# The second FFN of a macaron block: weights as the stationary operand and tokens streamed, from its third chunk on

## The edit

From its third chunk on (`TALL`, step 16) the second FFN is laid out as the first: for each of the chunk's tiles the weight tile is held still and the core's own 128 tokens are streamed, 12 matmuls of 128 columns per tile over gate and up. The chunk's transposes (`turn`) are gone, and the product writes straight into the PSUM bank that the split reads. The norm's factor can't be applied per partition in that layout, so the tokens are scaled once (`scaled_h`), turned (`turn_scaled_h`) and split again (`own_h_hi`, `own_h_lo`); the router's weights are spread over 128 columns and turned too (`own_comb`, `turn_own_weights`, `own_cb`). Steps 14 and 15 keep the old layout.

```diff
@@ -79,6 +79,8 @@
 
 
 N_F0, N_F1, N_A0, N_A1, N_O, N_F2 = range(6)
+
+TALL = STEPS_1 + 2
 NORMS = 6
 
 
@@ -260,6 +262,10 @@
         x_mid = xx[:, 0, :]
         sm, og = (xm["v"].rearrange("p k (a t) -> p a k t", a=2)[:, i] for i in range(2))
         out_sb = xm["k"][:, 0, :]
+        scaled_h = h[:, 0, :]
+        own_comb = power_t[:, 0:P]
+        own_cb = cb[:, 0:P]
+        own_h_hi, own_h_lo = h_hi[:, :, P:SEQ], h_lo[:, :, P:SEQ]
         z = out_sb
 
         G, U, T, Y = ([pb(f"{n}{i}") for i in range(2)] for n in "GUTY")
@@ -323,6 +329,8 @@
         g_done, u_done, sil_done, scaled_done, inter_done, turned, it_hi_done, it_lo_done, down_done = (
             sem(n) for n in ("g_done", "u_done", "sil_done", "scaled_done", "inter_done", "turned",
                              "it_hi_done", "it_lo_done", "down_done"))
+        scaled_h_done, scaled_h_turned, own_h_hi_done, own_h_lo_done = (
+            sem(n) for n in ("scaled_h_done", "scaled_h_turned", "own_h_hi_done", "own_h_lo_done"))
         ffn_added, rstd_halved = sem("ffn_added"), sem("rstd_halved")
 
         (ha_done, ha_pre, ha_first, xx_done, xx_pre_done, xm_done, xm_pre_done, xm_g_done, pre_scaled, g_scaled, ru_done,
@@ -355,7 +363,7 @@
 
         def inter_of(s):
 
-            if s < STEPS_1:
+            if s < STEPS_1 or s >= TALL:
                 return T[s % 2][:, 0:width(s)]
             return inter[:, s % NR, 0:width(s)]
 
@@ -421,9 +429,9 @@
                     by = by.rearrange("p (t n) -> p t n", n=SEQ)
                     weight = cb.unsqueeze(1).broadcast_to([P, len(PAIRS[s]), SEQ])
                 else:
-                    pool.wait_ge(comb_done, 1)
-                    by = by.rearrange("p (t e q) -> p t e q", e=E, q=EQ)
-                    weight = comb[:, 0, :].unsqueeze(1).unsqueeze(3).broadcast_to([P, n // P, E, EQ])
+                    pool.wait_ge(cb_done, 2)
+                    by = by.rearrange("p (t n) -> p t n", n=P)
+                    weight = own_cb.unsqueeze(1).broadcast_to([P, n // P, P])
                 nc.gpsimd.tensor_tensor(by, by, weight, ALU.mult).then_inc(scaled_done, 1)
 
             for s in range(LATE[0] + 1, STEPS_1 - 1):
@@ -567,7 +575,7 @@
             def it_high(s):
                 if s == LATE[0]:
                     act.wait_ge(first_scaled, 1)
-                elif s < STEPS_1:
+                elif s < STEPS_1 or s >= TALL:
                     act.wait_ge(inter_done, s + 1)
                 else:
                     act.wait_ge(turned, s - STEPS_1 + 1)
@@ -722,8 +730,14 @@
                     route(True)
                     sigmoid(True)
                 silu(s)
+                if s == STEPS_1:
+                    act.wait_ge(scaled_h_turned, 1)
+                    nc.scalar.copy(own_h_hi, by_k(half(Y[1], 0))).then_inc(own_h_hi_done, 1)
                 if s > STEPS_1:
                     it_high(s - 1)
+                if s == TALL - 1:
+                    act.wait_ge(cb_turned, 2)
+                    nc.scalar.copy(own_cb, Y[1][:, C:C + P]).then_inc(cb_done, 1)
             it_high(STEPS - 1)
 
         @block.vector
@@ -788,9 +802,7 @@
                 else:
                     dve.wait_ge(sil_done, s + 1)
                 dve.wait_ge(u_done, s + 1)
-                if s >= STEPS_1 + NR:
-                    dve.wait_ge(turned, s - STEPS_1 - NR + 1)
-                elif 2 <= s < STEPS_1:
+                if 2 <= s < STEPS_1 or s >= TALL:
                     dve.wait_ge(it_lo_done, s - 1)
                 if s == 1:
 
@@ -909,6 +921,9 @@
                 if again:
                     nc.vector.tensor_scalar(comb[:, 0, :], chosen[:, 0, :], g1[:, 1, 0:1], ROUTE_SCALE,
                                             ALU.mult, ALU.mult).then_inc(comb_done, 1)
+                    nc.vector.tensor_scalar(own_comb.rearrange("p (e q) -> p e q", q=EQ),
+                                            chosen[:, 0, :].unsqueeze(2).broadcast_to([P, E, EQ]), g1[:, 1, 0:1],
+                                            ROUTE_SCALE, ALU.mult, ALU.mult).then_inc(wide_done, 1)
                     return
                 dve.wait_ge(h_turned, 2)
                 for t in range(2):
@@ -1110,6 +1125,8 @@
             nc.vector.tensor_scalar(half_rstd[:], rstd[:, N_F2 % 2:N_F2 % 2 + 1], 0.5, None,
                                     ALU.mult).then_inc(rstd_halved, 1)
             h_low(True)
+            nc.vector.tensor_scalar(scaled_h, h[:, 1, :], rstd[:, N_F2 % 2:N_F2 % 2 + 1], None,
+                                    ALU.mult).then_inc(scaled_h_done, 1)
 
             nc.vector.tensor_tensor(z, half(T[0], 0), ln_w, ALU.mult).then_inc(z_step, 1)
             dve.wait_ge(z_step, 1)
@@ -1118,11 +1135,20 @@
                                            in1=x[:, OWN, :], op0=ALU.mult, op1=ALU.add).then_inc(att_added, 1)
             dve.wait_ge(att_added, 1)
 
-            def first_steps():
+            def own_h_low():
+                dve.wait_ge(own_h_hi_done, 1)
+                nc.vector.tensor_tensor(own_h_lo, by_k(half(Y[1], 0)), own_h_hi.bitcast(F32),
+                                        ALU.subtract).then_inc(own_h_lo_done, 1)
+
+            def first_step():
+                product(STEPS_1)
+                own_h_low()
+
+            def second_step():
                 product(STEPS_1 + 1)
                 it_low(STEPS_1)
 
-            route(True, lambda: None, lambda: None, lambda: product(STEPS_1), first_steps)
+            route(True, lambda: None, lambda: None, first_step, second_step)
             scale_here(STEPS_1 + 1)
             for s in range(STEPS_1 + 2, STEPS):
                 product(s)
@@ -1191,6 +1217,16 @@
                         wait_split(pe, piece_of(c, gu))
                         for k in range(K):
                             mm = three(out, hi[:, k], lo[:, k], h_hi[:, k, :], h_lo[:, k, :], k == 0, k == K - 1)
+                elif s >= TALL:
+
+                    c = s - STEPS_1
+                    pe.wait_ge(own_h_hi_done, 1)
+                    pe.wait_ge(own_h_lo_done, 1)
+                    for n in range(CHUNK[c]):
+                        out, cols = bank[s % 2][:, n * P:(n + 1) * P], slice(n * P, (n + 1) * P)
+                        hi, lo = (columns(part, c, gu)[:, :, cols] for part in (w_hi, w_lo))
+                        for k in range(K):
+                            mm = three(out, hi[:, k], lo[:, k], own_h_hi[:, k], own_h_lo[:, k], k == 0, k == K - 1)
                 else:
 
                     c = s - STEPS_1
@@ -1211,8 +1247,6 @@
                     pe.wait_ge(own_scaled, 1)
                 else:
                     pe.wait_ge(inter_done, s + 1)
-                if s >= STEPS_1 + 2:
-                    pe.wait_ge(it_lo_done, s - 1)
                 for t in range(width(s) // P):
                     mm = nc.tensor.transpose(T[s % 2][:, t * P:(t + 1) * P], inter[:, s % NR, t * P:(t + 1) * P], ident)
                 mm.then_inc(turned, 1)
@@ -1222,6 +1256,19 @@
                 for t in range(2):
                     mm = nc.tensor.transpose(T[1][:, t * P:(t + 1) * P], comb_wide[:, t, :], ident)
                 mm.then_inc(cb_turned, 1)
+
+            def turn_scaled_h():
+
+                pe.wait_ge(scaled_h_done, 1)
+                for k in range(K):
+                    mm = nc.tensor.transpose(by_k(half(Y[1], 0))[:, k, :], scaled_h[:, k * P:(k + 1) * P], ident)
+                mm.then_inc(scaled_h_turned, 1)
+
+            def turn_own_weights():
+
+                pe.wait_ge(wide_done, 3)
+                pe.wait_ge(own_h_lo_done, 1)
+                nc.tensor.transpose(Y[1][:, C:C + P], own_comb, ident).then_inc(cb_turned, 1)
 
             def down(s):
                 pe.wait_ge(it_lo_done, s + 1)
@@ -1432,10 +1479,14 @@
                     gate_up(s, 0)
                     gate_up(s, 1)
 
-                if s == STEPS_1 + 2:
+                if s == STEPS_1:
+                    turn_scaled_h()
+                if s == TALL:
                     down(s - 2)
-                if STEPS_1 <= s - 1 < STEPS:
+                if STEPS_1 <= s - 1 < TALL:
                     turn(s - 1)
+                if s == TALL:
+                    turn_own_weights()
                 if STEPS_1 < s - 2:
                     down(s - 2)
```

## What the kernel has to compute

```python
def _layernorm(x, axis=-1, eps=1e-05):
    m = jnp.mean(x, axis=axis, keepdims=True)
    v = jnp.var(x, axis=axis, keepdims=True)
    return (x - m) / jnp.sqrt(v + eps)
...
def _L0_ffn_ref(hidden_states, ...):
    topk_idx, topk_weight = _gate(hs, gate_weight, e_score_correction_bias)   # 6 of 16 experts, 2 of 4 groups
    comb = jnp.zeros((T, E), hs.dtype).at[jnp.arange(T)[:, None], topk_idx].add(topk_weight)
    out = jnp.zeros_like(hs)
    for e in range(E):
        g = hs @ gate_proj[e].T
        u = hs @ up_proj[e].T
        inter = jax.nn.silu(g) * u
        out = out + comb[:, e:e + 1] * (inter @ down_proj[e].T)
    y = out.reshape(b, s, h)
    sg = hidden_states @ shared_gate_w.T
    su = hidden_states @ shared_up_w.T
    shared_out = jax.nn.silu(sg) * su @ shared_down_w.T
    return y + shared_out
...
x = x + 0.5 * _L0_ffn_ref(_layernorm(x, axis=-1), ...)
x = x + _L0_attn_ref(_layernorm(x, axis=-1), ...)
x = x + 0.5 * _L0_ffn_ref(_layernorm(x, axis=-1), ...)
```

## Where the time went without the edit

| | before |
|---|---|
| time, median of 3 runs (us) | 127.47 (127.44 to 127.8) |
| the profiled execution's own time (us) | 127.42 |
| its span in the profile, slowest core (us) | 125.3 |
| TensorE matmul busy | 116.8 us, 93% of the span |
| VectorE, ScalarE, GpSimd busy (us) | 85.5, 66.6, 44.5 |
| TensorE busy from 101 to 122.7 us | 21.67 of 21.70 us, granted clock 1.00 |

### Profiler output for the unedited kernel

One profiled execution on the slowest core, in us unless ns is written; L12 is line 12 of the kernel. 1 busy time (PEld: TensorE's weight loads), 2 busy tenths in 40 slices (PEclk: granted clock), 3 DMA queues, 4 the chain that ended last, 5 costly groups with the idle time before them and its releaser, 6 DMA issues.

```text
span 125.3 us, 2365 instructions; the slowest of 8 cores (123.9 to 125.3 us)
## 1 busy us (share of the span) xinstructions
PE 116.8 (93%) x860; PEld 106.4 (85%) x860; DVE 85.5 (68%) x180; ACT 66.6 (53%) x124; POOL 44.5 (36%) x54
## 2 busy tenths in 40 slices
PE   5999999999999999998998996998899999999991
PEld 5889899999899999998987895675589888898990
DVE  0667899869786696658886999999377762440451
ACT  4466882596744864684675789805045323232320
POOL 4010000472516433444597367979000043033200
PEclk9999999999999999999999999999999999999999
DMA  3999997764688327992000000000000000000001
GB/s 90 198 256 265 318 326 191 186 173 160 165 285 240 103 59 203 260 347 98 5 0 0 0 0 5 3 0 3 0 0 0 5 0 0 0 0 0 5 0 42
DMA packets 4187, 12.50 MB, mean 100 GB/s; under 512 B 592, under 2 KB 1232, under 8 KB 4048
## 3 DMA queue, kind: packets, MB, share of 16 engines
q1 hardware_dynamic: 3888, 12.19, 33.8%
q10 hardware_dynamic: 288, 0.16, 0.4%
HBM read 12.22 MB, written 0.13 MB: 99 GB/s over the span
## 4 chain that ended last, share of the span: by engine, by line
PE 33%; issue 19%; DVE 15%; POOL 14%; DMA 8%; ACT 7%; SPq 1%; POOLq 0%; DVEq 0%
POOL sil L427 12%; DMA raw<-in_w 8%; PE G L1201 5%; PE U L1201 5%; PE Y L1136 4%; PE Y L1138 3%; PE Y L1137 3%; DVE w_lo L782 3%; PE G L1205 2%; PE U L1205 2%; DVE raw L1037 2%; PE T L1217 2%; ACT L506 2%; DVE turned_sb L833 2%; DVE stats L743 1%
## 5 line engine op out<-in xcount | busy, mean ns | idle before, releaser
L427 POOL TENSOR_TENSOR sil<-sil,cb 128x512 f32<-128x512 f32 (+1 forms) x11 | 16.6, 1517 | 37.2 <-ACT sil L561 22.2
L782 DVE TENSOR_TENSOR w_lo<-raw,w_hi 128x1024 fp32r<-128x1024 f32 (+2 forms) x21 | 22.9, 1102 | 0.9 <-ACT w_hi L553 0.8
L1136 PE MATMUL Y<-w_hi,turned_sb 128*128 128x256 f32 x75 | 21.9, 291 | 0.9 <-DVE w_lo L782 0.4
L1137 PE MATMUL Y<-w_hi,turned_sb 128*128 128x256 f32 x75 | 20.9, 279 | 0.0
L1138 PE MATMUL Y<-w_lo,turned_sb 128*128 128x256 f32 x75 | 20.9, 278 | 0.0
L553 ACT CAST w_hi<-raw 128x1024 fp32r<-128x1024 f32 (+2 forms) x20 | 19.1, 973 | 2.8 <-DMA raw<-in_w 2.8
L578 ACT CAST turned_sb<-T 128x512 fp32r<-128x512 f32 (+2 forms) x21 | 11.3, 539 | 10.5 <-PE T L1217 8.3
L1136 PEld LDWEIGHTS Y<-w_hi,turned_sb 128*128 128x128 f32 x75 | 14.1, 188 | 1.9 <-DVE turned_sb L833 1.0
L803 DVE TENSOR_TENSOR T<-sil,U 128x512 f32<-128x512 f32 (+1 forms) x14 | 8.9, 637 | 10.0 <-POOL sil L427 9.8
L427 POOL TENSOR_TENSOR sil<-sil,comb 128x512 f32<-128x512 f32 (+1 forms) x5 | 5.4, 1076 | 25.9 <-ACT sil L564 25.9
L561 ACT ACTIVATE sil<-G 128x512 f32<-128x512 f32 (+1 forms) x14 | 7.8, 555 | 12.7 <-PE G L1138 12.6
(11 more groups left out here) (203 smaller groups left out, 271.6 us busy)
## 6 DMA issues: line engine op xcount, KB each, us to landing
raw<-in_w SPq DMA_DIRECT2D x15, 512.0 KB, 5.1
aw<-in_aw SPq DMA_DIRECT2D x1, 1280.0 KB, 10.0
raw<-in_w SPq DMA_DIRECT2D x3, 384.0 KB, 7.1
raw<-in_w SPq DMA_DIRECT2D x3, 256.0 KB, 3.7
cst<-in_consts SPq DMA_DIRECT2D x1, 514.5 KB, 6.8
x<-in_x ACTq DMA_DIRECT2D x1, 128.0 KB, 3.4
x<-in_x SPq DMA_DIRECT2D x1, 128.0 KB, 3.2
power_t<-in_decay_rows SPq DMA_DIRECT2D x1, 128.0 KB, 6.7
```

Source lines behind the costliest of these rows:

```text
L427: nc.gpsimd.tensor_tensor(by, by, weight, ALU.mult).then_inc(scaled_done, 1)
L782: nc.vector.tensor_tensor(piece(w_lo, i), raw[:, i % RAW, 0:n], piece(w_hi, i).bitcast(F32), ALU.subtract).then_inc(lo_done, 1)
L1136: nc.tensor.matmul(out, m_h, w_h, start=first, stop=False)
L1137: nc.tensor.matmul(out, m_l, w_h, start=False, stop=False)
```

## A guess before measuring

TensorE was taken to bound the kernel in the second FFN. Slower pairs +10.7 to +12.2 us, transposes -2.0 and turns +0.35 gave 9 to 10.5 us more, likeliest 137.3 us, range 125.5 to 139.0 us.

## Measured

The kernel now needs 7.4% more time.

The kernel takes 136.99 us against 127.47 us before, 1.0737 of it (95% interval 1.0713 to 1.0761). The profiled execution took 136.79 us. One of the kernel's six executions took 150.94 us, with the four cores of one die at a mean granted clock of 0.82 to 0.83, and the ratio leaves it out.

A forecast was written before the change was run, and what follows sets the result against it.

The forecast's parts named there:

- the rival: Gate and up, second FFN: loads run behind one another faster, pairs cost 0.058 us, about 125.8 us; chance about 1 in 5.
- That TensorE bounds the stage: Second FFN: the chain of waits is an unbroken row of TensorE matmuls, so only its instruction stream's cost counts.
- The load's price: Gate and up, chunks three to seven: 0.108 to 0.115 us for each of 216 pairs, 10.7 to 12.2 us more.
- The f32 products of 128 columns: Clock-keeping products, starting some 0.115 us apart, taken to agree with the estimated 108 ns per 128-column load.
- The saving of the transposes: Chunks three to seven, second FFN: 18 tiles' transposes of 0.11 us removed, about 2.0 us less, all on the chain.
- The turns added: Three added turns of 128 columns cost about 0.35 us.
- The still slower case: Gate and up: short fp32r products run like f32, two passes of 0.115 us each, near 162 us; chance 1 in 10.

## Afterwards

### Why the prediction was right

**The main cause is the weight load in front of each short product.** Gate and up were cut from streams of 512 columns into streams of 128, each behind a load of a 128-column weight tile. Such a load keeps TensorE for 0.112 us, about twice the 0.058 us in which 128 columns stream. The 216 pairs (a load and its product) take 24.3 us where these products took 12.6, and the kernel went from 127.47 to 136.99 us. With half of each weight tile loaded and the same tokens streamed, a pair fell from 0.112 to 0.060 us and the kernel from 136.99 to 127.87 us; with three quarters loaded, to 0.085 us and 131.89 us. With full loads and 96 of the 128 tokens streamed, on cores whose granted clock held at 1.00, pairs stayed 0.111 us apart: the columns streamed don't set the distance.

**How much the number says:** the likeliest time, 137.3 us, and the chance of 0.77 for slower are borne out. The range of 125.5 to 139.0 us also held the rival's 125.8, so that a time within it says little.

**That TensorE bounds the stage, so that only its stream counts,** held: after its start it never waits in the second FFN of the changed kernel, and the stage's +9.9 us is its own.

**The load's price was estimated from two kinds of load,** 107 ns for 32 columns and 188 ns for 128, and 0.108 to 0.115 us a pair were forecast. Measured were 0.112 us, and from 96 to 128 columns loaded the distance grew by 0.84 ns a column, the figure that the two durations had given. The duration of a load (190 ns) holds a fixed part that overlaps the load ahead; the difference of two durations was the right reading, and the duration itself would have forecast nearly twice as much. The Trainium skill (TensorE: Matmul & The Clock Gate, section LDWEIGHTS (loading the stationary operand)) puts a load at its columns divided by 1.2 in nanoseconds, from which I estimate 107 ns for 128 columns and 80 ns for 96. The traces agree within some 5 ns at the full clock, with pairs 112 and 85 ns apart; behind 64 columns the 60 ns are no price of the load, as the streaming takes 58. The same page of the Trainium skill (section Back-to-back issue gap) gives about 81 ns for sustained pairs with 128 columns. Here, with fp32r, it is 112 ns, and the measurement decides.

**The f32 products of 128 columns were used as support with a doubt,** that f32 may be slow for its own reason. The doubt stays right: what sets the distance of those products wasn't tested, and the load's price doesn't rest on them. It is shown by the runs that narrowed the load. Their distance was also read a little high, as 0.115 us: the 12 products take 1.50 us with the end of the last, but from the first start (91.08 us) to the twelfth (92.31) there are 11 steps of 0.112 us.

**The saving of the transposes was put at 2.0 us, all on the chain.** Left out alone they gave about 1.5 us (126.27 us for the kernel), since the last down product but one then waits 0.4 us for the split of its activations. In the changed kernel no such wait shows, and the sum with the full 2.0 gives +10.0 us where the stage took +9.9. This step of the prediction fits the change as made and not the transposes alone.

**The turns added** (three transposes for the scaled tokens and the router's weights) were put at 0.35 us; they took 0.33.

**The other side,** 125.8 us if a pair cost what its columns do, was ruled out by the load. Yet with a pair at 0.060 us (half of each tile loaded) the kernel still took 127.87 us, no less than before: the router's turned weights, the silu behind them and the scaling then make a down product wait, 0.8 us together with a second wait. The rival's time was therefore too low for this program, even with its condition met. **The still slower case,** two passes of 0.115 us a pair, isn't seen in any pair at the full clock.

### What to carry to other kernels

Count weight loads beside columns: where every product has its own load, a stream shorter than the load costs the load, and here 128 columns in fp32r cost what 256 do (0.112 us against 0.11 to 0.12). Choose the operand to hold still by which of the two gives long streams; transposing what comes out in the wrong layout can be far cheaper (2.0 us here) than doubling the price of every product (11.7 us). Read a load's price from how durations differ with its width, or from the distance of starts, not from one duration.

### What the hardware showed unexpectedly

The granted clock fell while TensorE's instructions were never idle in the profile. With full loads and 64 tokens streamed every 0.11 us, TensorE was busy 5.00 of every 5.00 us from 100 us on, and yet the clock of the profiled core fell from 1.00 to 0.50, which is 1.2 GHz, three times, near 103, 113 and 123 us, in the middle of such pairs. It was back at 1.00 near 110 and 120 us, and after the third fall only at about 150 us. The mean over the span was 0.87 to 0.91 on all eight cores. With 96 tokens it fell on four cores in the profiled execution and held at 1.00 on the other four. With 128 tokens it held on all eight cores in five executions and fell on four cores in a sixth; behind half loads it held in all ten. The kernel that streams 64 tokens thus took 157.51 us against 136.99. The falls went with shorter streams behind full loads, but why the clock fell isn't shown. At half the clock the pairs behind full loads started 0.21 us apart in place of 0.11: the load slows with the clock too.
